# Rounding keys by a 16-bit output, moving zeros and semaphore clears to other engines, and turning the values' maximum earlier in a decoder layer

### Which function is being tuned?

```python
q = (x @ Wq + bq).reshape(1, B * N, H, hd)            # 1024 queries, 16 heads of 16
kv = (cond @ Wkv + bkv).reshape(1, -1, 2, H, hd)      # 4 * 1601 = 6404 keys and values
q = _fq_sym(q * scale, axis=-1)
k = _fq_sym(k, axis=-1)                               # s = max|k| / 127, q = round(k / s) * s
v = _fq_sym(v, axis=2)                                # one maximum per column over all keys
attn = _fq_unsigned(softmax(einsum('bhqd,bhkd->bhqk', q, k)), axis=-1)
out = einsum('bhqk,bhkd->bhqd', attn, v)
```

### What was edited?

- The keys' multiply by 1/s writes an int16 tile (the conversion rounds), and the add and subtract that rounded them on VectorE is gone. ScalarE copies the int16 tile back to f32 (`widen`) as the last item of its step.
- K0 is zeroed by ScalarE, in 13 pieces of 512 columns, one in each of the first 13 steps over the keys. GpSimd no longer does it in the queries.
- The block of SyncE that cleared the delta rule's semaphores is gone. GpSimd clears them during the queries, after it zeroed `qi`.
- The queries' projections have four PSUM tiles in place of two and are all issued ahead of the first turn.
- The values' maximum is turned before the keys of the last full pair, and its steps are spread before the last 4 keys, where both came after all keys.
- At the start of the attention, GpSimd's zeroing of K1 waits until VectorE has written its constants.

```diff
 # phase_queries, GpSimd
             last.then_inc(zeros_ready, 1)
-            nc.gpsimd.memset(K0[:], 0.0)
+            for s in taken:
+                pool.sem_clear(s)
 # phase_queries, TensorE
             def project(i):
                 pe.wait_ge(norm.xnT_ready, i + 1)
-                if i >= 2:
-                    pe.wait_ge(*step_of(i - 2, 1))
...
-            project(0)
-            project(1)
             for i in range(PAIRS):
-                if i + 2 < PAIRS:
-                    project(i + 2)
+                project(i)
+            for i in range(PAIRS):
                 turn(i)
 # phase_keys_values
+        ki = [sb(f"k_int{i}", [P, PAIR, NH, HD], I16) for i in range(K_RING)]
 # SyncE
+            sp.wait_ge(k0_clear, CLEARS)
             load_head(sp, K0, k_dram, 0, k0_in)
 # TensorE
                 if i <= LAST:
                     project(i)
+                elif i == LAST + 1:
+                    turn_maximum()
+                else:
+                    spread_steps()
                 if i >= 2:
                     turn_keys(i - 2)
-            pe.wait_ge(v_seen, 2 * LAST + 3)
...
 # ScalarE
+            def widen(i):
...
+                done, value = step_of(i, 6)
+                act.wait_ge(done, value)
+                nc.scalar.copy(k[i % K_RING][0:rows, 0:n], ki[i % K_RING][0:rows, 0:n]).then_inc(done, 1)
+            def clear_head(n):
+                columns = slice(n * BANK, min((n + 1) * BANK, KEYS))
+                nc.scalar.activation(K0[:, columns], consts[:, 0:columns.stop - columns.start], ACT.Copy,
+                                     scale=0.0).then_inc(k0_clear, 1)
             for i in range(LAST + 3):
                 if i + 1 <= LAST:
                     keep_turned(i + 1)
+                if i < CLEARS:
+                    clear_head(i)
                 for half in range(2):
                     if 1 <= i <= LAST + 1:
                         part(i - 1, half)
                     if i >= 2:
                         keep_keys(i - 2, half)
+                if i <= LAST:
+                    widen(i)
 # VectorE
-                nc.vector.tensor_tensor(kk, kk, a.unsqueeze(3).broadcast_to([rows, n, NH, HD]), ALU.mult).then_inc(done, 1)
-                at(6)
-                nc.vector.tensor_scalar(kk, kk, ROUND, ROUND, ALU.add, ALU.subtract).then_inc(done, 1)
+                nc.vector.tensor_tensor(ki[i % K_RING][0:rows, 0:n], kk, a.unsqueeze(3).broadcast_to([rows, n, NH, HD]),
+                                        ALU.mult).then_inc(done, 1)
 # phase_attention, GpSimd
+            pool.wait_ge(const_ready, 1)
             nc.gpsimd.memset(K[1][:], 0.0).then_inc(zeros_ready, 1)
 # layer
-            with nc.Block() as block:
-                @block.sync
-                def _(sp):
-                    for s in taken:
-                        sp.sem_clear(s)
```

More of the change, by code:

```diff
@@ L1275 @@
 STEPS = FULL // PAIR
+BANK = 512
 Q_RING = 3
@@ L1343, in load_contexts, with phase_queries @@
         sp.dma_start(cx[i % CX_RING][:], source).then_inc(cx_in[i % CX_RING], 16)
-def phase_queries(nc, sem, x_sb, consts, Q3T, sq_all, K0, wkv, bkv, cx, wkv_in, cx_in, dram):
+def phase_queries(nc, sem, x_sb, consts, Q3T, sq_all, taken, wkv, bkv, cx, wkv_in, cx_in, dram):
     with ExitStack() as ctx:
@@ L1361, in phase_queries @@
         qi = [sb(f"qi{i}", [P, PAIR, NH, P], BF16) for i in range(2)]
-        q_ps = [ctx.enter_context(nc.psum_tensor(f"q_ps{i}", [P, PAIR, NH, HD], F32)) for i in range(2)]
+        q_ps = [ctx.enter_context(nc.psum_tensor(f"q_ps{i}", [P, PAIR, NH, HD], F32)) for i in range(NT // PAIR)]
         t_ps = [ctx.enter_context(nc.psum_tensor(f"qt_ps{i}", [P, NH // 2, P], BF16)) for i in range(2)]
@@ L1412, in quantise @@
                 dve.wait_ge(q_full, i + 1)
-                last = nc.vector.tensor_tensor(qq, q_ps[i % 2][:], bq[:].rearrange("p (h d) -> p h d", h=NH).unsqueeze(1)
+                last = nc.vector.tensor_tensor(qq, q_ps[i][:], bq[:].rearrange("p (h d) -> p h d", h=NH).unsqueeze(1)
                                                .broadcast_to([P, PAIR, NH, HD]), ALU.add)
@@ L1452, in project @@
                     for k in range(KD):
-                        last = nc.tensor.matmul(q_ps[i % 2][:, c].rearrange("p h d -> p (h d)"), xnT[:, k, t * P:(t + 1) * P],
+                        last = nc.tensor.matmul(q_ps[i][:, c].rearrange("p h d -> p (h d)"), xnT[:, k, t * P:(t + 1) * P],
                                                 wq[:, k, :], start=(k == 0), stop=(k == KD - 1))
@@ L1522, in phase_keys_values @@
         sv_ps = ctx.enter_context(nc.psum_tensor("sv_ps", [P, KD, P], F32))
-        identb_ready = sem("kv_identb_ready")
+        identb_ready, k0_clear = sem("kv_identb_ready"), sem("k0_clear")
         cx_full = [sem(f"cx_full{i}") for i in range(PAIR)]
@@ L1535, in phase_keys_values @@
         LAST = STEPS
+        CLEARS = (KEYS + BANK - 1) // BANK
         ctx_rows = dram["ctx"].rearrange("b s d -> (b s) d")
@@ L1621, in turn_keys, with turn_maximum, spread_steps @@
                     last.then_inc(kT_full, 1)
+            def turn_maximum():
+                pe.wait_ge(v_seen, 2 * LAST + 3)
+                for kk in range(KD):
+                    last = nc.tensor.transpose(sv_ps[:, kk, :], vmax[:, kk * P:(kk + 1) * P], ident)
+                last.then_inc(vmax_full, 1)
+            def spread_steps():
+                pe.wait_ge(sv_step, 3)
+                for kk in range(KD):
+                    last = nc.tensor.transpose(sv_ps[:, kk, :], rsv_col[:, kk:kk + 1].broadcast_to([P, P]), ident)
+                last.then_inc(rsv_full, 1)
             turn(0)
@@ L1657, in part @@
                 nc.scalar.copy(k3[i % 2][0:rows, 0:n, :, which, :], k[i % K_RING][0:rows, 0:n]).then_inc(done, 1)
+            def widen(i):
+                rows, n = rows_of(i), chunks_of(i)
+                done, value = step_of(i, 6)
+                act.wait_ge(done, value)
+                nc.scalar.copy(k[i % K_RING][0:rows, 0:n], ki[i % K_RING][0:rows, 0:n]).then_inc(done, 1)
             def keep_keys(i, half):
@@ L1762, in _ @@
                 rests(i)
-BANK = 512
 GA = BANK
@@ L2339, in _, with rest_of_layer @@
             add(NT - 1)
-def rest_of_layer(nc, sem, x_sb, consts, dram):
+def rest_of_layer(nc, sem, x_sb, consts, early, taken, dram):
     with ExitStack() as ctx:
@@ L2361, in rest_of_layer @@
                 cx = [kv.enter_context(nc.sbuf_tensor(f"cx{i}", [P, PAIR, D], F32)) for i in range(CX_RING)]
-                phase_queries(nc, sem, x_sb, consts, Q3T, sq_all, K0, wkv, bkv, cx, wkv_in, cx_in, dram)
+                phase_queries(nc, sem, x_sb, consts, Q3T, sq_all, taken, wkv, bkv, cx, wkv_in, cx_in, dram)
+                early.close()
                 phase_keys_values(nc, sem, consts, Vq, K0, wkv, bkv, cx, wkv_in, cx_in, k0_in, sv_col, k_dram, dram)
@@ L2384, in layer @@
         consts = sb("consts", [P, C_COLS])
+        early, taken = ExitStack(), []
         with ExitStack() as attn:
-            taken = []
             def sem(name):
-                taken.append(attn.enter_context(nc.semaphore(name)))
+                taken.append(early.enter_context(nc.semaphore(name)))
                 return taken[-1]
@@ L2404, in layer @@
             phase_delta_rule(nc, sem, x_sb, xnT, consts, G_all, B_all, EG_all, lane_dram, weights, loaded, dram)
-            with nc.Block() as block:
-                @block.sync
-                def _(sp):
-                    for s in taken:
-                        sp.sem_clear(s)
         def sem(name):
             return ctx.enter_context(nc.semaphore(name))
-        rest_of_layer(nc, sem, x_sb, consts, dram)
+        rest_of_layer(nc, sem, x_sb, consts, early, taken, dram)
 def kernel(**inputs):
```

### What does the profiler show before the change?

How to read it: one execution, slowest core, us unless ns; L and a number is a source line. 1 busy time by engine, 2 the same in 40 slices (tenths; PEclk the granted TensorE clock), 3 DMA queues, 4 the chain that set the end, 5 groups by cost and what they waited for, 6 DMA issues and landing times. The chain is left out here.

```text
span 2745.8 us, 57237 instructions
## 1 busy us (share of the span) xinstructions
PE 2467.5 (90%) x21361; PEld 1681.7 (61%) x21552; DVE 2229.1 (81%) x4517; ACT 1906.0 (69%) x4308; POOL 672.6 (24%) x966
## 2 busy tenths in 40 slices
PE   5899999999999999997785899999988999999777
PEld 3688887888888888786442444444444444444444
DVE  4577777776677777776798999999999999999666
ACT  4566555565556655552565899999999999999722
POOL 2445545445444554532364000000000000000000
PEclk9999999999999999998997999999999999999889
DMA  2001011110010101101242799999999999999710
GB/s 53 15 22 24 23 24 24 23 22 20 13 25 22 24 23 24 24 9 33 50 117 69 158 201 199 201 199 204 198 197 195 196 198 205 199 197 200 151 50 12
DMA packets 926283, 263.88 MB, mean 96 GB/s; under 512 B 882484, under 2 KB 920120, under 8 KB 925240
## 3 DMA queue, kind: packets, MB, share of 16 engines
q1 hardware_dynamic: 926008, 260.21, 46.6%
HBM read 43.72 MB, written 15.08 MB: 21 GB/s over the span
## 5 line engine op out<-in xcount | busy, mean ns | idle before, releaser
L2027 DVE TENSOR_REDUCE gmax<-a_ps 128x1 f32<-128x512 f32 (+1 forms) x1664 | 1003.6, 661 | 15.2 <-PE a_ps L1920 7.4
L1998 ACT ACTIVATE prob<-e_ps,bias,sq_all 128x1024 int16<-128x1024 f32 (+1 forms) x896 | 981.5, 1096 | 40.4 <-PE e_ps L1930 40.1
L1930 PE MATMUL e_ps<-K,Q3T 128*128 128x512 bf16 (+1 forms) x1601 | 483.7, 374 | 86.5 <-ACT prob L1998 57.6
L1920 PE MATMUL a_ps<-K,Q3T 128*128 128x512 bf16 (+1 forms) x1536 | 510.9, 374 | 25.3 <-DVE ln L2056 22.7
L919 DVE SCALAR_TENSOR_TENSOR conv<-raw,cw,conv 128x1024 f32<-128x1024 f32 x192 | 285.4, 1487 | 60.5 <-ACT conv L745 58.6
L1930 PEld LDWEIGHTS e_ps<-K,Q3T 128*128 128x128 bf16 x1664 | 126.1, 97 | 285.0 <-ACT prob L1998 232.0
L1946 PEld LDWEIGHTS o_ps<-Vq,pT 128*128 128x128 f16 (+1 forms) x6528 | 227.1, 96 | 97.8 <-DMA pT<-prob 22.3
L1920 PEld LDWEIGHTS a_ps<-K,Q3T 128*128 128x128 bf16 x1664 | 151.1, 97 | 165.5 <-DVE gmax L2027 36.8
L1946 PE MATMUL o_ps<-Vq,pT 128*128 128x16 bf16 (+1 forms) x6528 | 232.6, 170 | 12.3 <-DMA pT<-prob 11.4
L437 PE MATMUL pj<-xnT,wk 128*128 128x512 f32 x512 | 237.1, 602 | 1.1 <-PEq L75 0.9
L744 ACT COPY raw<-pj 128x512 f32<-128x512 f32 x128 | 74.8, 585 | 211.4 <-PE pj L437 211.4
(11 more groups left out here) (254 smaller groups left out, 4558.2 us busy)
## 6 DMA issues: line engine op xcount, KB each, us to landing
wk<-in_L_attn_W_qkvz SPq DMA_DIRECT2D x16, 768.0 KB, 4.5
K<-k_parts SPq DMA_DIRECT2D x16, 600.4 KB, 7.0
k_parts<-k3T SPq DMA_DIRECT2D x25, 384.0 KB, 4.3
cx<-in_ctx SPq DMA_DIRECT2D x25, 256.0 KB, 4.3
pT<-prob SPq DMA_TRANSPOSE x384, 3.9
wo<-in_L_attn_W_out SPq DMA_DIRECT2D x16, 256.0 KB, 2.7
lane_n_dram<-NT SPq DMA_DIRECT2D x256, 8.0 KB, 1.5
lane_n<-lane_n_dram SPq DMA_DIRECT2D x16, 128.0 KB, 2.0
```

The costliest lines, as they stand in the source:

```text
L1920: nc.tensor.matmul(a_ps[(i % UNITS + k) % ARING][:, 0:ga(k).stop - ga(k).start], Q3T[:, which(j, i), t * P:(t + 1) * P], K[hp][:, ga(k)], ...
L1930: last = nc.tensor.matmul(e_ps[(i + k) % 2][:, s - lo:e - lo], Q3T[:, which(j, i), t * P:(t + 1) * P], K[hp][:, s:e], start=True, stop=True)
L1998: nc.scalar.activation(prob[parity(i)][:, ge(k)], e_ps[(i + k) % 2][:, 0:ge(k).stop - ge(k).start], ACT.Exp, bias=bias[parity(i)][:, 0:1], ...
L2027: nc.vector.tensor_reduce(gmax[parity(i)][:, k:k + 1], a_ps[(i % UNITS + k) % ARING][:, 0:ga(k).stop - ga(k).start], AX_X, ALU.max).then_i ...
```

### What were the times without the change?

| stretch, us from the start of the span | length | PE busy | DVE busy | ACT busy | POOL busy | granted TensorE clock |
|---|---|---|---|---|---|---|
| end of the delta rule and the clears, 1276.00 to 1290.40 | 14.40 | 5.52 | 5.73 | 1.33 | 0.02 | 0.88 |
| queries, 1290.40 to 1333.00 | 42.60 | 22.64 | 26.85 | 19.66 | 9.98 | 0.76 |
| keys and values, 1333.00 to 1478.00 | 145.00 | 125.03 | 139.31 | 85.31 | 92.45 | 1.00 |
| last keys, maximum, rounded values, 1478.00 to 1506.20 | 28.20 | 5.89 | 18.59 | 17.93 | 5.36 | 0.50 |
| start of the attention, 1506.20 to 1521.00 | 14.80 | 7.65 | 14.02 | 0.00 | 5.32 | 0.62 |

### What happened to the run time?

The edit saved 1.4% of the run time.

The changed kernel took 2710.81 us (median of 4 runs, 2704.27 to 2716.08), the kernel before 2750.67 (median of 4, 2748.59 to 2754.99). The ratio is 0.9858 with a 95% interval of 0.9843 to 0.9872: 1.4% faster, about 40 us. The profiled execution of the changed kernel took 2704.27 us, with a span of 2702.5; it is the fastest of its four runs.

What follows compares the result with a forecast made beforehand. Barriers part the stages, so every touched stage was taken to lie on the path and gains to add: 6.5 + 5.5 + 3 + 7 + 3.5 + 5 = 30.5 us off 2751.5, so 2721 us, range 2712 to 2734.

Steps and rivals of the forecast that it cites:

- Clears: Before the queries: without SyncE's block a plain barrier under 1 us stays, and GpSimd has time for its clears; 6.5 us saved.
- Zeros of K0: In the queries: without GpSimd's memset beside the eight normalising operations, the rows are ready about 5.5 us earlier.
- Fourth projection: In the queries: issued ahead of the turns, it costs VectorE no wait (3.26 us before); about 3 us off.
- Keys: Steps over the keys: VectorE loses the rounding, but GpSimd's and TensorE's work limits the gain; 0.28 us over 25 steps, 7 us.
- The new work on ScalarE: Steps over the keys: the new copy and the zeros on ScalarE fit while GpSimd works.
- The rival that feared this queue: In the keys: ScalarE's 1.2 us of copy and zeros delay hand-overs, steps exceed 7 us, about 2760 us; slower given 0.02.
- Maximum: After the keys: the values' maximum, turned earlier, still waits for the last full pair's turn; 3.5 us off VectorE's 6.01 wait.
- Start of the attention: The cast of 5.33 us beside the memset of K1 held back the constants; alone it took 0.23 us; 5 us saved.
- The untouched attention should take as long as before: The attention code that the change doesn't touch: no change in its time.

Runs made afterwards that it cites:

- the two waits: Kernel before, with GpSimd zeroing K0 only after VectorE wrote the normalised rows and K1 only after VectorE wrote its constants; 2729.98 us, ratio 0.9942.

### Why was the prediction right in direction and too cautious in size?

**What sped the kernel up.** It became 40 us faster (2750.67 to 2710.81 us, ratio 0.9858). From the end of the delta rule to the first maximum of the attention, which holds everything that the change touches, the two traces have 229.3 and 194.4 us, 34.9 less: 7.1 in the gap for the semaphore clears, 7.7 in the queries, 11.2 in 24 steps over the keys, 3.9 between the last full pair of keys and the values, 5.2 at the start of the attention, and 0.1 more at the start of the keys. The largest part is the keys' rounding, and over half of the 34.9 (11.2 + 5.2 + about 5 of the queries) has one cause: VectorE and GpSimd no longer hold each other up. With the keys' rounding changed alone, 24 steps took 124.44 us for 135.67; with everything but that, 135.70. With both operations kept on VectorE and only the product between them moved to PSUM, they took 126.22, so 9.45 of the 11.23 us come without an operation less in VectorE's list.

**How the two engines hold each other up.** The timeline of the kernel before shows the rounding without GpSimd beside it, then a step, and GpSimd's third operation of a step without VectorE beside it:

```profile
1341.62 0.43 DVE L1728 TENSOR_SCALAR kq<-kq 128x512 f32<-128x512 f32 x1
...
1344.48 0.62 DVE L1720 TENSOR_SCALAR k_s<-k_am 128x32 f32<-128x32 f32 x1
...
1345.73 0.69 DVE L1726 TENSOR_TENSOR kq<-kq,k_am 128x512 f32<-128x512 f32 x1
1345.80 1.63 POOL L1759 TENSOR_TENSOR k<-kq,k 128x512 bf16<-128x512 f32 x1 [0.73 <-ACT k L1657]
...
1346.45 1.26 DVE L1728 TENSOR_SCALAR kq<-kq 128x512 f32<-128x512 f32 x1
...
1347.79 1.06 POOL L1754 TENSOR_TENSOR kq<-kq,k_s 128x512 f32<-128x512 f32 x1 [0.36 <-DVE kq L1728]
...
1481.94 1.15 POOL L1759 TENSOR_TENSOR k<-kq,k 128x512 bf16<-128x512 f32 x1 [0.73 <-ACT k L1657]
```

VectorE's multiply begins 0.07 us ahead of GpSimd's third operation, which then takes 1.63 us; with VectorE idle, at the end of the keys, it took 1.15. The rounding is issued while that operation runs and ends 0.28 us after it: 1.26 us, where alone it took 0.43. GpSimd's next operation then waits for the rounding. So each step had two collisions around the third operation, one lengthening GpSimd and one VectorE. A third one is the small operation that makes the keys' scales: it took 0.62 us and ended 0.03 us after GpSimd's second operation, and 0.17 us where GpSimd was idle. The changed kernel's timeline has fewer:

```profile
1392.54 1.27 DVE L1754 TENSOR_TENSOR k_int<-kq,k_am 128x512 int16<-128x512 f32 x1
...
1393.99 1.16 POOL L1786 TENSOR_TENSOR k<-kq,k 128x512 bf16<-128x512 f32 x1 [0.73 <-ACT k L1668]
...
1397.34 1.35 DVE L1750 TENSOR_TENSOR vmax<-vmax,vstep 128x256 f32<-128x256 f32 x1
...
1398.98 0.69 DVE L1754 TENSOR_TENSOR k_int<-kq,k_am 128x512 int16<-128x512 f32 x1
1399.13 1.56 POOL L1786 TENSOR_TENSOR k<-kq,k 128x512 bf16<-128x512 f32 x1 [0.73 <-ACT k L1668]
```

In one step the multiply waits for GpSimd's second operation and the third runs its 1.16 us free; in the next it is the values' running maximum that waits for GpSimd's second operation (1.35 us, where it took 0.42 in the step before), and the multiply comes first, so that the third takes 1.56. The page "SBUF — State Buffer" of the Trainium skill, section "Who interferes with whom", says that VectorE in a two-port mode, or with two SBUF inputs against a GpSimd operation that reads SBUF, shares a port pair with GpSimd, and that whichever issues first has it for the whole instruction. The traces here agree with that rule: the rounding that read PSUM took 0.69 us in the middle of GpSimd's operation and waited for nothing, while the multiply with two SBUF inputs still held GpSimd to 1.64 us. What GpSimd lost is somewhat less than what was left of the multiply: 0.48 us with 0.62 left in the kernel before, 0.40 with 0.54 left in the changed one.

**Steps of the prediction, in order.**

- Clears, 6.5 us forecast: right. The gap went from 7.45 to 0.33 us, 7.1; with the clears alone moved it was 0.33 too. GpSimd's clears held nothing up.
- Zeros of K0, 5.5 us: right in mechanism, slightly high. With a wait that only lets the normalising go first, and the memset still on GpSimd, the eight operations took 2.80 us for 8.00 and the stretch before the first bias 11.20 us; traces without the wait have 15.67 to 16.59, so 4.5 to 5.4 us.
- Fourth projection, 3 us: somewhat high, about 2 us. VectorE's wait of 3.26 us is gone, but the stage ends with ScalarE's copies, and those caught up only in part: from the first bias to the keys it took 23.99 us with the order changed alone, 25.16 to 26.69 with the old one. Part of that spread is TensorE's granted clock in this stretch: where it is 0.86 or 0.87, the old order took 26.69 and the new one 23.99; where it is 0.93, the old one took 25.16 to 25.84 and the new one 23.68.
- Keys, 7 us: this is the step that failed, a term that was mis-sized, with 11.2 measured. The prediction said that GpSimd's three operations and two hand-overs take 5.3 us a step and TensorE's work about as long, and took 0.28 us off each step. Both floors were wrong for the changed kernel. GpSimd's 5.3 held the 1.64 us of an operation that VectorE's multiply lengthened at each step; once VectorE ran ahead, that happened in every other step only (mean 1.36). And TensorE's 5.3 was a sum of printed durations, which overlap: in steps where it waited for nothing they were 4.87 us apart. Steps fell to 5.19 us. The floor would have held had the multiply kept its place: with the rounding read from PSUM, GpSimd had no idle time before its first operation and the step was 5.26.
- The new work on ScalarE: right. 24 steps took 124.44 us both with and without the zeros in ScalarE's list. The rival that feared this queue was wrong.
- Maximum, 3.5 us: right, 3.9 (6.28 to 2.41 us); with TensorE's order changed alone it was 3.9 as well.
- Start of the attention, 5 us: right, 5.2. The cast took 0.16 us for 5.33, also where the two waits were the only edit.
- "The untouched attention should take as long as before": not so in the two profiled executions. Up to the end of the delta rule the changed kernel was 4.9 us shorter, behind the first maximum of the attention 3.4 us.

**What the range missed.** The touched stretches, 34.9 us, would have given 2715.8, inside the range of 2712 to 2734; the forecast sum was 30.5. The other 5 us of the median's fall aren't in them. Over the eight profiled executions, whose code is the same outside those stretches, the rest (start to the end of the delta rule, and first maximum of the attention to the end) ran from 2508.1 us (the changed kernel) to 2519.5 (the rounding alone); 2516.5 in the kernel before. That spread goes the way of the medians that missed their parts: the two waits' median fell by 16.5 us for 10 in its stretches (its rest 2511.4), the rounding's by 7.3 for 11.2.

The rest also goes along with TensorE's granted clock over the whole span (in four of the eight traces its first 41 us or more have no record of the clock). The three traces with a mean of 0.978 or 0.979 have 2508.1 to 2511.4 us, the two with 0.977 have 2516.2 and 2516.5, and the three with 0.973 or 0.974 have 2515.1 to 2519.5. Two pieces show it at close range. The gates' 32 matmuls near the start took 7.06 us in the kernel before and 3.76 in the changed one; in the trace that has both lengths they took 275 ns each at a granted clock of 1.00 and 421 at 0.50. The start of the keys, from the first instruction to the first full pair, took 14.67 and 14.78 us in the kernel before and the changed one, at a clock of 1.00, and 15.94 to 16.36 in the other six traces, at 0.89 or 0.90. So the clock is behind a part of the spread: of the 4.9 us that the changed kernel gained up to the end of the delta rule, 3.3 are the gates' matmuls. Whether the change itself moved the clock outside its stretches or chance did was not settled; 2712 as the lower end left no room for it.

### What carries over to other kernels?

Before an engine's busy time is taken as its floor, compare the same operation where its neighbour is idle: GpSimd's 1.64 us against 1.15, VectorE's 1.26 against 0.43 were the whole key to this loop, and an operation that reads or writes PSUM instead can be slower alone (0.69 us) and faster in place. In both places of this kernel a long memset of GpSimd was better behind VectorE's short operations that others waited for: a wait gave about 5 us each time. For TensorE take the distance between starts in steps without a wait, 4.87 us here, not the sum of printed durations, 5.3, which overlap. And where code that no edit touches changes its time, look at the granted clock of that stretch first.

### What did the runs show of the hardware that was not expected?

- An operation can lengthen a neighbour without any semaphore between them, and the page shows it as busy time: the third GpSimd operation, 1638 ns before, 1357 after, 1641 with the rounding in PSUM, for the same work.
- Steps that are equal in code alternate, 4.87 and 5.54 us (TensorE's turns of the changed kernel at 1327.90, 1332.77 and 1338.31), as the order of two issues changes from one to the next.
- The same 32 small matmuls at the start took 421 ns each in four profiles, 275 in three, and changed from 275 to 421 on the way in one, at the moment when the granted clock fell from 1.00 to 0.50. In the three with 275 ns the clock is on record as 1.00 while they ran. In the four with 421 ns the profile has no record of the clock before 41 us, and the 1.00 that the profile's tables print there stands for a missing record; that their clock was at the lower level is read from the 421 ns alone.
